# A new order of the work on all engines in a gated delta-rule kernel with eight cores

**Trace summary.** The page is one execution under the profiler, slowest core; times in us unless marked ns, Lnnn a source line. Parts: engine busy times, 40 slices in busy tenths (PEclk is TensorE's granted clock), DMA queues, the critical chain, the costliest instruction groups (busy, mean ns, idle before and its releaser), DMA issues.

```text
span 974.2 us, 33102 instructions; the slowest of 8 cores (958.2 to 974.2 us)
## 1 busy us (share of the span) xinstructions
PE 912.8 (94%) x10804; PEld 677.2 (70%) x10804; DVE 815.8 (84%) x2420; ACT 749.8 (77%) x2372; POOL 385.3 (40%) x636
## 2 busy tenths in 40 slices
PE   4868999999999999999999998999999899998898
PEld 3644667777777777777777776777667677776687
DVE  3688999999999999999999997898989798884352
ACT  1676888898988888888888887888788798865420
POOL 2132235444544444453535444444434452624400
PEclk9877999999999999999999999999999999999999
DMA  5123333323232322314232434242343332323200
GB/s 167 47 56 92 70 86 67 87 64 87 64 88 55 101 45 59 97 40 111 42 96 59 86 65 82 45 100 54 58 91 57 71 64 40 67 30 101 88 0 22
DMA packets 185176, 68.20 MB, mean 70 GB/s; under 512 B 172816, under 2 KB 173328, under 8 KB 184752
## 3 DMA queue, kind: packets, MB, share of 16 engines
q1 hardware_dynamic: 183712, 65.31, 30.2%
q10 hardware_dynamic: 1296, 0.79, 0.3%
HBM read 54.79 MB, written 7.08 MB: 64 GB/s over the span
## 4 chain that ended last, share of the span: by engine, by line
PE 74%; issue 8%; DVE 7%; ACT 5%; POOL 2%; DMA 2%; SPq 0%; DVEq 0%; ACTq 0%; POOLq 0%
PE pb L2269 16%; PE x_ L2445 6%; PE v_ L2327 5%; PE x_ L2420 5%; PE y L2343 5%; PE x_ L2457 4%; PE pb L2292 4%; PE pb L2315 3%; PE q_ L2465 3%; PE j_ L2409 3%; PE q_ L2430 3%; PE j_ L2401 2%; PE j_ L2367 2%; PE j_ L2356 2%; PE j_ L2388 2%
## 5 line engine op out<-in xcount | busy, mean ns | idle before, releaser
L1496 DVE SCALAR_TENSOR_TENSOR cv_th<-raw,conv_par,cv_th 128x512 f32<-128x512 f32 x336 | 249.6, 747 | 22.0 <-ACT cv_th L832 21.0
L2269 PE MATMUL pb<-ht,wa 128*128 128x512 f32 (+1 forms) x512 | 242.3, 576 | 3.7 <-ACT vs L878 2.5
L2269 PEld LDWEIGHTS pb<-ht,wa 128*128 128x128 f32 x512 | 90.7, 198 | 41.8 <-issue 35.1
L1565 DVE TENSOR_TENSOR solve_tmp<-blocks,tinv 64x15 f32<-64x15 f32 (+7 forms) x480 | 112.6, 235 | 6.4
L1568 DVE TENSOR_TENSOR tinv<-tinv,solve_tmp 64x15 f32<-64x15 f32 (+7 forms) x480 | 111.1, 231 | 6.3
L933 ACT ACTIVATE us_end<-x_,sca 128x128 f32<-128x128 f32 x224 | 70.8, 372 | 42.6 <-PE x_ L2445 41.1
L840 ACT ACTIVATE dec<-gm,table 128x128 f32<-128x128 f32 x256 | 86.8, 403 | 3.8 <-POOL gm L540 2.7
L828 ACT ACTIVATE raw<-pb 128x512 f32<-128x512 f32 x112 | 66.4, 593 | 29.6 <-PE pb L2269 28.9
L588 POOL TENSOR_TENSOR gt<-ob,sg 128x256 f32<-128x256 f32 x64 | 47.4, 740 | 102.5 <-PE v_ L2338 100.2
L832 ACT ACTIVATE cv_th<-pb,conv_par 128x512 f32<-128x512 f32 x112 | 87.3, 779 | 0.5
L594 POOL TENSOR_SCALAR ssq<-ssq 128x2 f32<-128x2 f32 x64 | 26.9, 420 | 141.1 <-ACT squares_o L945 140.4
(11 more groups left out here) (196 smaller groups left out, 2045.0 us busy)
## 6 DMA issues: line engine op xcount, KB each, us to landing
wa<-w_qkv SPq DMA_DIRECT2D x32, 512.0 KB, 5.5
gm<-g_scratch SPq DMA_DIRECT2D x32, 512.0 KB, 5.3
wc<-w_c SPq DMA_DIRECT2D x16, 512.0 KB, 4.4
l_scratch<-lt SPq DMA_DIRECT2D x128, 32.0 KB, 1.7
t16t<-t_scratch SPq DMA_DIRECT2D x32, 128.0 KB, 2.4
minv<-turned SPq DMA_DIRECT2D x128, 32.0 KB, 2.0
blocks<-l_scratch SPq DMA_DIRECT2D x64, 32.0 KB, 2.2
t_scratch<-tinv SPq DMA_DIRECT2D x64, 32.0 KB, 1.9
```

Of the source, the lines that this page charges most:

```text
L1496: dve.scalar_tensor_tensor(out=cv[:, i, :], in0=raw[:, i, TAIL - j:TAIL - j + TOK], scalar=conv_par[:, a.k, i, j:j + 1], in1=cv[:, i, :], ...
L1565: step = dve.tensor_tensor(prod, coef, row, ALU.mult)
L2269: last = mm(PB[i % 2][:, 0:tokens.stop - tokens.start], wa[a.p][:, k, i * P:(i + 1) * P], ht[a.half][:, k, tokens], start=(k == 0), stop=( ...
```

**Timings so far.**

| what | value |
|---|---|
| time, median of 2 runs | 985.98 us (976.15 and 995.81) |
| the profiled execution's own time | 975.72 us |
| its span, slowest core | 974.2 us (all cores 958.2 to 974.2) |
| busy: TensorE (PE), VectorE (DVE), ScalarE (ACT), GpSimd (POOL) | 912.8, 815.8, 749.8, 385.3 us |
| granted TensorE clock, mean over the core's span | 0.982 |

**Computes.**

```python
h = layernorm(x) * (1 + ca) + sa
qkv = silu(causal_conv1d(h @ W_qkv, conv_w, conv_b))          # 4 taps
beta, g = sigmoid(h @ W_b), -exp(A_log) * softplus(h @ W_a + dt_bias)
q, k = l2norm(q) / sqrt(128), l2norm(k)
for t in range(1024):                                          # per head, state 128x128
    state = state * exp(g[t])
    delta = beta[t] * (v[t] - k[t] @ state)
    state = state + outer(k[t], delta)
    core[t] = q[t] @ state
x = x + ga * ((rms(core) * gamma * sigmoid(h @ W_z)) @ W_out)
h = layernorm(x) * (1 + cb) + sb
x = x + gb * ((silu(h @ W_gate) * (h @ W_up)) @ W_down)
```

**Patch.** The lists of all five engines are written anew: over a steady pair (`slot`), in `head` (now the first four pairs, so the steady slots run over 8 pairs) and in `tail` (the last four pairs, with the feed-forward part at its end). The operations are the same; waits that stood once in a list are moved into the functions that need them. The layer norm is split into its statistics and its normalization. The diff, cut to the places that matter (SP, then DVE, then PE; the lists of ACT and POOL are permuted likewise):

```diff
@@ SP (transfers) @@
             def slot(p, f, p1, f1, p2, f2, p3, f3, f4):
-                load_wc(f3); solved_back(f3); load_rows(Item(f2.n + 1)); diagonals_in(f3); blocks_out(f2)
-                solved_back(p2); load_wa(Item(p1.n + 1)); load_wa(Item(f1.n + 1))
-                load_rows(Item(p1.n + 1)); diagonals_in(p2); blocks_out(p1)
+                load_rows(f1); diagonals_in(p2); blocks_out(p1); solved_back(f2); load_wa(p)
+                load_rows(p); load_wc(f2); diagonals_in(f2); blocks_out(f1); solved_back(p1); load_wa(f)
             def head():
-                load_wa(i1); load_wa(i2); store_rows(0); load_rows(i0); store_rows(1); load_rows(i1); blocks_out(i0)
+                load_wa(i2); load_wa(i1); store_rows(0); load_rows(i0); store_rows(1); load_wc(i3); load_wc(i1)
+                load_rows(i1); blocks_out(i0); load_rows(i2); load_wa(i3); blocks_out(i1); solved_back(i0)
...
@@ DVE @@
             def head():
-                normed(0); modulation(0); normed(1)
...
-                half_identity(); residual_gates(); modulation(1); log_columns()
...
+                token_statistics(0); modulation(0); normed(0); token_statistics(1); normed(1)
...
+                copied_rows(); tap(i0, 11); silu(i0, 2); silu(i0, 3)
+                residual_gates(); log_columns(); half_identity(); key_scalars(i0)
+                systems(i0, 0..3); tap(i1, 0..6); silu(i1, 1); tap(i1, 7); solve(i0, 0..4); tap(i1, 8)
+                solve(i0, 5); tap(i1, 9); solve(i0, 6); tap(i1, 10); silu(i1, 0); solve(i0, 7..8)
...
+                solve(i0, 21..27); modulation(1)
             def tail():
...
-            after_attention(0); after_attention(1); gated_unit(0..15)
+                after_attention(0); normed_again(0); after_attention(1); gated_unit(0); normed_again(1)
+                gated_unit(1..15)
@@ PE @@
             def slot(p, f, p1, f1, p2, f2, p3, f3, f4):
-                w_rows(p2, 1); make32(f2); v_rows(f1, 0); state_product(p2, 1); v_rows(f1, 1); project_out(f3, 1)
-                key_product(p2, 2); join32(f2); project(p, 0, 0); to_value_channels(f3, 2); w_rows(p2, 2)
...
+                w_rows(p2, 1); project_out(f3, 0); join32(f2); v_rows(f1, 1); state_product(p2, 1)
+                project_out(f3, 1); key_product(p2, 2); project(p, 0, 0); project(p, 1, 0)
+                project(p, 0, 1); project(p, 1, 1); w_rows(p2, 2); project(p, 2, 0); make64(f2)
+                to_value_channels(f3, 2); state_product(p2, 2); project(p, 2, 1); project(p, 3, 0)
...
             def head():
-                modulation(0); to_channels(0)
-                project(i0, 0..1); to_channels(1); project(i0, 2); gate_inputs(); project(i0, 3)
-                residual_gates(); modulation(1); k_rows(i0); gram(i0, 0); row_decays(); table_decays()
-                v_rows(i0, 0..1); column_decays(); project(i1, 0..3)
-                zero_outputs(); gram(i1, 0); k_rows(i1); gram(i1, 1); q_rows(i1); banks_free()
+                modulation(0); modulation(1); to_channels(0)
+                project(i0, 0..1); to_channels(1); project(i0, 2..3); gate_inputs(); k_rows(i0)
+                residual_gates(); gram(i0, 0); row_decays(); v_rows(i0, 0); table_decays(); v_rows(i0, 1)
+                column_decays(); project(i1, 0..2); banks_free(); project(i1, 3)
+                k_rows(i1); gram(i1, 0); q_rows(i1); gram(i1, 1); v_rows(i1, 0..1)
+                project(i2, 0..3); gram(i2, 0); k_rows(i2); zero_outputs()
+                join16(i0); v_rows(i2, 0); make32(i0); v_rows(i2, 1); join32(i0); project(i3, 0..1)
...
@@ PE, the feed-forward part @@
-            half_to_channels(0); gate_and_up(0..4); half_to_channels(1); gate_and_up(5..15); down(0..1)
+                half_to_channels(0); gate_and_up(0..1); half_to_channels(1); gate_and_up(2..15); down(0..1)
```

More of the change, by code:

```diff
@@ L288, in adaln_block, with slots @@
         wa_in, wc_in = [S["wa0"], S["wa1"]], [S["wc0"], S["wc1"]]
[L290 to L297, removed]
+        def slots(slot, first, last):
+            for m in range(first, last):
+                slot(*(Item(HALVES * m - back) for back in (0, -1, 2, 1, 4, 3, 6, 5, 7)))
         ba_rows = X[:, :].rearrange("p (c h) -> p c h", c=NCC)
@@ new lines, in slot, with head @@
+            def slot(p, f, p1, f1, p2, f2, p3, f3, f4):
+                load_rows(f1)
+                diagonals_in(p2)
+                blocks_out(p1)
+                solved_back(f2)
+                load_wa(p)
+                load_rows(p)
+                load_wc(f2)
+                diagonals_in(f2)
+                blocks_out(f1)
+                solved_back(p1)
+                load_wa(f)
+            def head():
+                load_wa(i2)
+                load_wa(i1)
+                store_rows(0)
+                load_rows(i0)
+                store_rows(1)
+                load_wc(i3)
+                load_wc(i1)
+                load_rows(i1)
+                blocks_out(i0)
+                load_rows(i2)
+                load_wa(i3)
+                blocks_out(i1)
+                solved_back(i0)
+                load_rows(i3)
+                diagonals_in(i0)
+                blocks_out(i2)
+                solved_back(i1)
+                load_rows(i4)
+                load_wa(i4)
+                load_wa(i5)
+                diagonals_in(i1)
+                blocks_out(i3)
+                solved_back(i2)
+                load_rows(i5)
+                load_wa(i6)
+                diagonals_in(i2)
+                blocks_out(i4)
+                solved_back(i3)
+                load_rows(i6)
+                diagonals_in(i3)
+                blocks_out(i5)
+                solved_back(i4)
+                load_rows(i7)
+                load_wa(i7)
+                diagonals_in(i4)
+                blocks_out(i6)
+                solved_back(i5)
+                load_wa(i9)
+                load_wc(i5)
+                load_rows(i8)
+                load_wa(i8)
+                diagonals_in(i5)
+                blocks_out(i7)
+                solved_back(i6)
@@ L638, in slot @@
[L638 to L646, removed]
-            def tail():
+                norm(f3, 1)
+                gates(f3, 1)
+                gated(f3, 1)
+                scaled(f3, 1)
+                key_norms(f1)
@@ new lines, in slot @@
+                gated(f3, 2)
+                first_columns(p)
+                mask_rows(p)
+                norm(f3, 2)
+                scaled(f3, 2)
+                gated(f3, 3)
+                norm(f3, 3)
+                scaled(f3, 3)
+                save_tail(p)
+                mask_state(p2)
+                start_solver(p)
+                key_norms(p)
+                first_columns(f)
+                query_scalars(f1)
+                gates(f2, 0)
+                mask_rows(f)
+                norm(f2, 0)
@@ new lines, in slot, with head @@
+                gated(f2, 0)
+                scaled(f2, 0)
+                start_solver(f)
+            def head():
+                for e in range(0, 2):
+                    deviations(e)
+                first_columns(i0)
+                key_norms(i0)
+                start_solver(i0)
+                mask_rows(i0)
+                scaled_beta()
+                save_tail(i0)
+                start_solver(i1)
+                first_columns(i1)
+                mask_rows(i1)
+                rest_beta()
+                key_norms(i1)
+                first_columns(i2)
+                mask_rows(i2)
+                start_solver(i2)
+                key_norms(i2)
+                save_tail(i2)
+                mask_rows(i3)
+                first_columns(i3)
+                query_scalars(i1)
+                key_norms(i3)
+                start_solver(i3)
+                first_columns(i4)
+                mask_rows(i4)
+                start_solver(i4)
+                mask_state(i0)
+                save_tail(i4)
+                key_norms(i4)
+                query_scalars(i3)
+                gates(i1, 0)
+                first_columns(i5)
+                gated(i1, 0)
+                mask_rows(i5)
+                norm(i1, 0)
+                start_solver(i5)
+                scaled(i1, 0)
+                gated(i1, 1)
+                norm(i1, 1)
+                key_norms(i5)
+                norm(i1, 2)
+                scaled(i1, 1)
+                gates(i1, 1)
+                gated(i1, 2)
+                mask_rows(i6)
+                scaled(i1, 2)
+                first_columns(i6)
+                gated(i1, 3)
+                norm(i1, 3)
+                scaled(i1, 3)
+                mask_state(i2)
+                key_norms(i6)
+                save_tail(i6)
+                gates(i3, 0)
+                first_columns(i7)
+                mask_rows(i7)
+                gated(i3, 0)
+                query_scalars(i5)
+                start_solver(i6)
+                norm(i3, 0)
+                scaled(i3, 0)
+                start_solver(i7)
```

(210 more changed lines are left out.)

4095 lines of the change are left out of this document (2714 added, 1381 removed).

**Estimate beforehand.** TensorE was taken to bound the kernel in the middle. Terms 4 + 7 - 1 + 2 gave 12 us at best, halved to 6 us off 976: 970 us predicted, range 954 to 988.

**Effect.** The kernel now needs 3.9% more time.

| | before | after |
|---|---|---|
| median (lowest) of all runs, us | 982.38 (974.65), 10 runs | 1016.66 (1012.79), 11 runs |
| ratio after / before | | 1.0391, 95% interval 1.0348 to 1.0435 |
| profiled execution: spans of the 8 cores, us | 958.2 to 974.2 | 989.3 to 1009.0 |
| busy PE, DVE, ACT, POOL, slowest core, us | 912.8, 815.8, 749.8, 385.3 | 928.5, 801.4, 748.3, 389.5 |
| mean granted TensorE clock, slowest core | 0.982 | 0.959 |

A forecast was written before the change was run, and what follows sets the result against it.

The forecast's parts named there:

- I charge 1 us net: Setup: second modulation block ahead of the first transposes delays first projections; net cost put at 1 us.
- 4 of the 4.7 us come back: Setup: of at least 4.7 us delay, some 4 return because the head later waits for decays, vector work and transfers.
- The 7 us to be won by the new setup order: Setup: interleaving solver steps with taps wins 7 us; TensorE was idle 8.39 us from 48 to 72 us.
- A new order can return at most what stalls there are: Steady pairs: TensorE is busy 119.38 of 120 us with unchanged products, so only existing stalls can be won.
- the 4 us forecast: Later steady pairs: two or three stretches with stalls lose less through slack in buffers and transfers, worth about 4 us.
- The 2 us to be won in the last four pairs: Last four pairs: a denser interleaving was expected to win 2 us.
- The handover stays: First gated add (920.82 us) to feed-forward products (931.36 us): no change, as the second half is ready no sooner.
- The named way to the other side, about 997 us: Delayed start goes through the head at low clock, TensorE waits for VectorE in saturated pairs; chance of slower 0.08.

**Why the prediction was wrong.**

The kernel became 3.9% slower (ratio 1.0391, 1.0348 to 1.0435), some 33 us on the mean of the eight cores. The forecast was 6 us faster. The new order holds TensorE up at the two ends of the program: 17.5 us are lost by the end of the first pair of items and 18.1 us in the last pairs and the feed-forward part, with 2.1 us won between. There is no single cause. The largest that an edit showed is the second block of modulation products, which now stands ahead of the first projections and waits for a late transfer: moving it back alone brought the end of the first pair forward by 6.9 us. The others are a stop of TensorE for a fetch of its own instructions in the first pair (about 6 us with what follows from it), the order of the last transfers (5.3 us) and the order of the last item (4.6 us). Some 10 us stay open.

- **The step that failed first: "I charge 1 us net" for the early second modulation block.** That block waits for a transfer that landed at 20.2 us in the kernel before and at 18.3 us in the kernel after, as was read. But the first projection came 8.1 us later (24.9 and not 16.8), where the forecast said at least 4.7: the block's own products, 3.55 us on the slowest core, stand behind the landing too. The argument that 4 of the 4.7 us come back, because the head later waits for vector work and not for TensorE, failed: with that block alone moved back behind the residual gates, the first projection came at 18.7 us, item 0's first state product at 107.8 and not 114.5, and item 2's 6.9 us earlier. So nothing of the late start had come back. The likely link is VectorE, which gets its input from those projections: on the slowest core it had done 27.9 us of work by 60 us where it had done 32.5 before the change, and from 60 to 110 us it was busy 42.3 us and not 44.1, so it didn't catch up. With the block moved back it had done 34.2 us by 60 us.
- **The 7 us to be won by the new setup order did not come.** From the first projection to item 0's first state product the new order took 89.7 us where the old took 86.2, and the first pair 57.0 where the old took 51.0. No term of the sum allowed for what happened in that pair: TensorE stopped for 3.0 to 4.2 us in the middle of 64 small products, on every core, and on the slowest core the granted clock went from 1.00 to 0.50 behind it. The stop is a wait for a fetch of instructions. TensorE's program is 22,953 instructions. Over eight kernels and 64 cores, 281 stops of over 1 us without a semaphore stand at 189 to 192 modulo 256 in the count of its instructions, and each ends 1.2 to 1.8 us behind the landing of a 16,384-byte packet in the queue of instructions (q8). On the mean of the eight cores they add up to 11.0 us after the change and 3.6 us before it. The one in the first pair sits at instruction 1982. With 128 idle instructions put ahead, the stop in the first pair went and others came in other joins at the same remainder. With 512 KB of weights issued later it took 2.1 us on the mean (16 cores of two runs) and not 3.6 (32 cores of four kernels), so bulk transfers ahead of it lengthen it. At a granted clock of 0.81 the first pair took 56.9 us without the stop and 64.4 and 65.0 us with it. Why the remainder is 190 and not 0, and why the same block cost at most 1.4 us in this join before the change, stays open. The Trainium skill, Runtime: NRT & Kernel Launch, section Instruction fetch mechanics, says that instructions come in blocks of 16 KiB, or 256 of them, over a DMA queue of the engine's own; by that rule, the trace agrees in the period of 256 and in q8's 89 packets for 1.46 MB. The page also calls that cost mostly hidden; where a block is used up by small products, the trace shows a stop of 4.20 us, and the measurement decides.
- **"A new order can return at most what stalls there are" in the steady pairs failed as a bound, though the net was near the 4 us forecast (2.1), by luck.** A clean pair fell from 51.9 to 50.9 us, though TensorE was busy 119.38 of 120 us before and 60.00 of 60 after: a full busy share doesn't say that the same products can't be packed closer. But the twelve pairs took 628.2 us where twelve clean ones would take 610.8. Of these 17.4 us, 7.3 lie in the two pairs from items 10 and 14 (54.0 and 55.1 us; 51.4 in each of the pairs behind them). The stops in these two sit at instructions 8893 and 11709, 2816 apart: two pairs are eleven blocks of 256 instructions, so the fetch came back to the same join. The rest was not taken apart.
- **The 2 us to be won in the last four pairs were a loss of 13.8 us.** 3.2 us of it lie between items 26 and 28 and 10.6 between 28 and 31. Of the latter 5.3 are the order of transfers: 2.5 MB for the feed-forward part were issued ahead of the last item's weights and its blocks of 32 KB, the last of which then took 9.41 us to land. With the last item's transfers put first, that stretch took 66.3 us and not 71.7. DMAs of all queues run on the same 16 DMA engines and interleave, says the Trainium skill (Trainium Kernel Development and Optimization, section Key Constraints); in the trace the small one waits for the large ones. The forecast did not look at the transfer lists of the tail. The cause of the other 8 us is open.
- **"The handover stays" failed.** Item 31 to TensorE's last product took 69.3 us where it took 65.1. With the last item and the feed-forward part in the old order it took 64.7, and the gain lies ahead of the first feed-forward product (26.1 us from item 31's first state product after the change, 22.3 before it and with the old order). The reasoning looked at VectorE's and TensorE's order from the gated add onward; the new order of the last item had put further waits between TensorE, ScalarE and GpSimd ahead of it.
- **The named way to the other side, about 997 us, had the direction and one of its two mechanisms.** The late start did travel through. TensorE waiting for VectorE in the saturated pairs was not it: from 100 to 700 us TensorE of core 0 waited 3.3 us for VectorE in the kernel after and 9.6 us for nothing that the profile shows (0.8 and 1.9 us before). Fetches, the tail's transfers and the last item made much of the rest.

Still open: some 2 us at the first projection and 3 us from there to item 0, which remain with the modulation block moved back; the 3.2 us from item 26 to 28; and 5.2 us from 28 to 31. In a run of three of these repairs together (modulation, weights, last transfers) the lowest time was 999.44 us, against 1012.79 for the change as made and 974.65 for the kernel before.

**What to carry to other kernels.**

Where a setup is bound by one engine, ask which engine feeds it, and keep every transfer that this feed doesn't need out of its way; in this kernel a start 6.2 us late was still 6.9 us late some 145 us on. In the list of transfers the last small ones on the path go ahead of the bulk of the next stage. A long unrolled program with bursts of tiny matrix products can stop once in a block of 256 of its own instructions: a stop in the middle of a group that has nothing to wait for, with the releaser given as "issue", is to be checked against the instruction count modulo 256, and against the packets of the instruction queue, before anyone looks for a missing dependency.

**What the hardware showed unexpectedly.**

- 281 stops of TensorE of 1.0 to 4.7 us, all at instruction positions 189 to 192 modulo 256 and all ending 1.2 to 1.8 us behind the landing of a packet of instructions; they come in other joins when 128 instructions are added, and the one in the first pair shrinks when a 512 KB transfer is moved away.
- One stop of 4.20 us is followed by 8 us at a granted clock of 0.50, and the pair in which it lies takes 6.0 us more than before on the mean of eight cores.
- In one execution all eight cores, of both dies, stood at a granted clock of 0.81 for over 110 us, with TensorE busy 40.00 of 40 us, and a pair took 56.7 us where it takes 50.2 at full clock. The Trainium skill, TensorE: Matmul & The Clock Gate, section Seeing it yourself, names such a third state of 13/16; the 0.81 agrees. In the profiled executions of the kernels before and after, under nearly the same load, no core showed it.
